# The memory's input normed and turned in each group's back, seven path buffers, another merge order

## The chip, the cores and the metric

The kernel runs on one core of one Trainium2 chip. The metric is the device time of one execution in microseconds; the time before is the median of three runs. Engines are named as in the profile: PE is TensorE, DVE is VectorE, ACT is ScalarE, POOL is GpSimd, SP is the engine that issues most DMAs.

## The reference, cut to what matters

An audio tower over 32 sequences of 256 steps with 64 features. A strided depthwise convolution with a norm leaves 128 tokens a sequence. Then four pairs of an attention layer and a feed-forward layer follow, each added to the state h and each fed the layer-normed state:

```python
h = _L0_tok_ref(x, ...)                                   # tokens
h = h + _L0_attn_ref(_layernorm(h), ...)                  # linear attention
h = h + _L0_ffn_ref(_layernorm(h), ...)                   # mixture, 8 experts, top 2
h = h + _L1_attn_ref(_layernorm(h), ...)                  # softmax attention
h = h + _L1_ffn_ref(_layernorm(h), ...)                   # mixture, 8 experts, top 2
h = h + _L2_attn_ref(_layernorm(h), ...)                  # 8 heads, gated
h = h + _L2_ffn_ref(_layernorm(h), ...)                   # tree of depth 7, 255 nodes
h = h + _L3_attn_ref(_layernorm(h), ...)                  # 8 heads, masked, no softmax
h = h + _L3_ffn_ref(_layernorm(h), ...)                   # memory: product keys, attention
```

The change is about the last line's `_layernorm(h)`: mean and variance over the 64 features of a token, no scale and no shift. The last layer needs it with the features on the partitions.

## The kernel before, in words

The 32 sequences are worked in 8 groups of four (512 tokens). A group has a front (tokens, attention 0, mixture 0, attention 1, mixture 1, attention 2: lines 318 to 916) and a back (the tree, `layer2_tree`, line 1028, and `layer3_attention`, line 1320). The kernel runs the front of group 0 alone beside the loading of the tree's weights; then a loop of 7 turns, each the front of group g+1 merged with the back of group g; then the back of group 7 alone. Between turns all engines meet at a barrier, and the semaphores are cleared.

Each layer is a generator per engine. It yields a due time between its steps. Inside the loop the due times aren't used: for each engine a string `ORDER` says, letter by letter, whether the next step is one of the front (f) or of the back (b). So each engine's queue has one fixed order, and an instruction that waits holds up all that stands behind it on its engine, of either stream. Where a stage has one stream only, or no order, the steps follow in the order of the program or of their due times.

The tree's back keeps products of a token's normed state and its turn bits ("paths") in `m.path`: 16 places for the first levels and then a ring of `CHUNK_RING` buffers of 4 places each. VectorE makes a chunk (line 1265, one product of path and turn bit), TensorE multiplies it by weights (line 1086), and before a buffer is written again VectorE waits until TensorE has used it. The first levels go by line 1278 and line 1271, and the turn bits come from lines 1292 to 1302.

The end of the front is attention 2: for 8 turns of heads it computes scores (line 785), their maximum (880, 881), exponentials (841), the scaled values (888, 891) and the mix (797); then the gate (897), the projection (812) and the last add (914), which writes the back's state for the next turn of the loop. The end of the back is attention 3: queries (1345), values (1357), Omega (1364), its mask (1417), the products (1377) and the add into `h_all` (1423).

After the loop's phase its buffers are given up, and the phase of the memory begins. A short block loads the selectors. Then a loop over the 8 groups runs `layer3_input`: VectorE copies the group's state out of `h_all` (line 1449), takes moments (265 to 270), ScalarE the root (283), VectorE scales (277), TensorE turns (296, each transpose twice, to both halves of the partitions), ScalarE copies the high half-precision part to `input_all` (1444), and VectorE subtracts it for the low part (1454). A barrier ends each turn. Then come `first_front` (its first DMA is line 1897), four turns of `some_units` and `last_back`.

Of the kernel before, what the change touches and what calls it, by code (L numbers as in the profile page):

```python
# [42 lines left out]
BASE = TREE_DEPTH - 3  # L43
RUNS = 2 ** BASE // RUN
SUBSETS = ((4,), (4, 5), (4, 5, 6), (4, 6), (5,), (5, 6), (6,))
CHUNK_RING = 8
WPIECE = 32
HEADS = 8
KEYS = 64
# [173 lines left out]
def chain_of(eng, sem):  # L223

    count = [0]

    def link(ins):
        count[0] += 1
        ins.then_inc(sem, 1)
        eng.wait_ge(sem, count[0])  # L230
    return link
# [1197 lines left out]
def layer3_input(nc, m, g):  # L1429

    s = m.back_stream
    norm = Norm(m, s, "l3i", s.h, s.n, s.nT, split=True)
    own = m.sem("l3i_dve")
    mine = m.input_all[:, bass.ts(g, TOK)]
    with nc.Block() as block:
        @block.tensor
        def _(pe):
            norm.pe_turn_twice(pe)

        @block.scalar  # L1440
        def _(a):
            norm.act_root(a)
            a.wait_ge(norm.inps, 1)
            a.copy(mine, m.ps[:, 0, :]).then_inc(norm.high, 1)

        @block.vector
        def _(v):
            link = chain_of(v, own)
            link(v.tensor_copy(s.h[:].rearrange("p b f -> p (b f)"), m.h_all[:, bass.ts(g, GS * F)]))
            norm.dve_moments(v, link)  # L1450
            norm.dve_scale(v, link).then_inc(norm.normed, 1)
            v.wait_ge(norm.high, 1)
            low = m.input_all[F:128, bass.ts(g, TOK)]
            v.tensor_tensor(low, m.ps[F:128, 0, :], low, ALU.subtract).then_inc(norm.low, 1)
            v.wait_ge(norm.low, 1)

ORDER = {
    "tensor":  # L1460
        "bbbbbbfbbbbbbbbbbfbfffbbbbfbfbbbbbfbbffbbbbbfbfbffbfbbffbffbfffbbbbfbfbfbbbfbfbbbbbbbfbbfbfbfbfbffbf"
        "fffffffffffffffffffbbbbfbbbbbfbfffbfffffbfbbffbbbffbbffbbbbbbbbbbbbffbbbffbbbfffbfb",
    "scalar":
        "bbbbbbfbbbbbbbffbfbbfbbbfbbfffbbffffffffffffffbbfffffffffbbffbbbffbffbffbbfbbfbbbbfbfbbfbf",
    "vector":
        "bbfffbbbbfbbbbfbfbfbfbfbbbbffbbbfffbfbfbfbfbbbbbbbfbfbffbffbfbbbbfbbfbbffbfffbbbbffbfbffffffffffffff"
        "bbffbffffffbffbbffbbffbbbbffbbbbbbfffbfffbffbf",
}

FRONT = ((0, layer0_tokens), (13.5, layer0_attention), (32, layer0_mixture), (57, layer1_attention), (76, layer1_mixture),  # L1470
         (113, layer2_attention))
BACK = ((0, layer2_tree), (98, layer3_attention))
WEIGHTS = ((0, tree_weights),)
LAST = 1000

# [635 lines left out]
def audio_tower(nc, win, pack, tree_w2, head, table, sel, wide, out, last=True, groups=GROUPS, heads=HEADS):  # L2111
    with ExitStack() as ctx:
# [22 lines left out]
        m.dram = {"win": win, "table": table, "head": head, "tree_w2": tree_w2}  # L2135
        m.ps = ctx.enter_context(nc.psum_tensor("ps", [128, BANKS, 512], F32))
        m.h_all = sb(ctx, "h_all", [128, SEQS * F])
        m.back_stream = Stream(ctx, nc, "back")
        m.ident16 = sb(ctx, "ident16", [128, 128], F16)
        cols = pack_columns()  # L2140
# [6 lines left out]
        with ExitStack() as phase:  # L2147
            sems_of = phase
            m.front_stream = Stream(phase, nc, "front")
            m.n2 = sb(phase, "n2", [128, GS, F])  # L2150
            m.small = sb(phase, "small", [128, 64])
            m.gate = sb(phase, "gate", [128, 4, GS, EXPERTS])
            m.l2max = sb(phase, "l2max", [128, 2, 16])
            m.l2sum = sb(phase, "l2sum", [128, 2, 16])
            m.weights16 = sb(phase, "weights16", [128, GS, 2 * EXPERTS], F16)
            m.weightsT = sb(phase, "weightsT", [2 * EXPERTS, TOK], F16)
            m.twice8 = sb(phase, "twice8", [2 * EXPERTS, EXPERTS], F16)
            m.of_pairs = sb(phase, "of_pairs", [2 * EXPERTS, EXPERTS, F], F16)
# [12 lines left out]
            m.level_gate = sb(phase, "level_gate", [128, TREE_DEPTH + 1, GS])  # L2171
            m.product = sb(phase, "product", [128, 2, TOK])
            m.gated = sb(phase, "gated", [128, 2, GS, F])


            paths = 2 ** BASE + CHUNK_RING * RUN
            m.path = sb(phase, "path", [128, paths, TOK], F16)
            m.shared = m.path[:].rearrange("p n t -> p (n t)").bitcast(F32)
            m.tree = m.shared[:, (paths - 12) * TOK // 2:].rearrange("p (i b n) -> p i b n", i=3, b=GS)
            by_bank = m.shared[:, 8 * TOK:14 * TOK].rearrange("p (k c) -> p k c", k=6)  # L2180
            m.omega, m.evals = by_bank[:, 0:4], by_bank[:, 4:6]

            with ExitStack() as loading:
                sems_of = loading
                load_weights(nc, m, pack, wide)
                nc.all_engine_barrier(sems_to_clear=used())
            sems.clear()
            sems_of = phase

            layers = lambda which, g: [(start, layer(nc, m, g)) for start, layer in which]  # L2190
            group(nc, layers(FRONT, 0), layers(WEIGHTS, 0), by_order=False)
            nc.all_engine_barrier(sems_to_clear=used())
            with nc.Fori(0, groups - 1) as g:
                group(nc, layers(FRONT, g + 1), layers(BACK, g))
                nc.all_engine_barrier(sems_to_clear=used())
            group(nc, [], layers(BACK, groups - 1))

            with nc.Block() as block:
                @block.sync
                def _(sp):  # L2200
                    sp.wait_ge(m.window_loaded, 16)

        if last:
            sems.clear()
            with ExitStack() as phase:
                sems_of = phase
                m.input_all = sb(phase, "input_all", [128, SEQS * T], F16)
                m.table = sb(phase, "table", [128, TABLES, CHUNKS * 2 * F])
                m.front = sb(phase, "front", [128, 256])
                m.scaled = sb(phase, "scaled", [128, 128])  # L2210
# [33 lines left out]
                with nc.Block() as block:  # L2244
# [6 lines left out]
                    def _(v):  # L2251
                        v.memset(m.shift[:, 0:1], -SHIFT)
                        v.memset(m.shift[:, 1:2], SHIFT)
                with nc.Fori(0, groups) as g:
                    layer3_input(nc, m, g)
                    nc.all_engine_barrier(sems_to_clear=used())
                lay = Memory3(m, groups, heads)
                first_front(nc, m, lay)
                nc.all_engine_barrier(sems_to_clear=used())
# [25 lines left out]
```

## Time and profile before

| | us |
|---|---|
| median of three runs | 4413.57 |
| lowest, highest | 4393.71, 4414.66 |
| the profiled execution | 4398.33 |
| its span, first to last instruction | 4396.3 |
| PE busy in the span | 4006.3 (91%) |
| DVE busy | 3168.6 (72%) |
| ACT busy | 2189.5 (50%) |
| POOL busy | 128.4 (3%) |

The stages can be read off the timeline: loading to 22.0, the first front with the tree's weights to 214.7, seven merged turns to 1548.85, the last back to 1667.15, the selectors and the inputs to 1735.45, the first front of the memory to 1766, and the units of the memory to the end. The mean granted clock of TensorE is 0.937 of full speed. A matmul's end is modelled, so a busy PE isn't PE at its peak.

### The profile page before, as it was taken

Reading aid. Unit: us, or ns where it says so; the run is one execution under the profiler, and the core shown is the slowest. Engines: PE = TensorE matmul, PEld = TensorE weight load, DVE = VectorE, ACT = ScalarE, POOL = GpSimd, SP = SyncE. Lnnn points to the kernel's source line nnn. Section 1 sums busy time; section 2 is a strip of 40 time slices with the busy share of each in tenths; the row PEclk is TensorE's granted clock in tenths of the full one; section 3 lists DMA queues with packets and bytes.
Section 4 is the critical chain, followed back from the end, with each engine's and each line's share of the span. In section 5 each row is a group of like instructions: output and inputs, shape, how many; then the busy total and the mean of one; then the engine's idle time right before and its main releaser. Section 6 shows DMA issues by size and latency. Waiting matters only on the chain. (4 is left out here: it accounts for less than half of the span.)

```text
span 4396.3 us, 54234 instructions
## 1 busy us (share of the span) xinstructions
PE 4006.3 (91%) x18144; PEld 2218.1 (50%) x18144; DVE 3168.6 (72%) x8796; ACT 2189.5 (50%) x3717; POOL 128.4 (3%) x268
## 2 busy tenths in 40 slices
PE   3697989889798983999999999999999999999998
PEld 2455555555555552455555455554455554555554
DVE  5376676657667654777777777877877777777786
ACT  3244344344434421555555555555555555555554
POOL 0000000000000000000000000000000000000000
PEclk9887989789798985999999999999999999999999
DMA  4000000000000000000000000000000000000000
GB/s 117 6 1 7 1 7 1 7 7 1 7 1 7 1 7 24 24 5 5 24 4 3 26 4 5 24 4 5 24 4 5 24 5 4 24 5 4 24 5 12
DMA packets 23345, 51.79 MB, mean 12 GB/s; under 512 B 10880, under 2 KB 19328, under 8 KB 20608
## 3 DMA queue, kind: packets, MB, share of 16 engines
q1 hardware_dynamic: 22896, 46.15, 3.5%
q8 instruction: 162, 2.65, 0.3%
q10 hardware_dynamic: 144, 1.82, 0.1%
q14 instruction: 143, 1.17, 0.1%
HBM read 46.91 MB, written 1.05 MB: 11 GB/s over the span
## 5 line engine op out<-in xcount | busy, mean ns | idle before, releaser
L1644 PE MATMUL ps<-wts,table 128*128 128x512 f32 x4096 | 1929.4, 594 | 0.0
L1718 ACT ACTIVATE exps<-ps,shift 128x1024 f32<-128x1024 f32 x1024 | 1140.1, 1114 | 1084.6 <-PE ps L1630 1084.6
L1763 DVE SCALAR_TENSOR_TENSOR wts<-ps,exps 128x1024 f32<-128x1024 f32 x1024 | 1254.0, 1225 | 544.1 <-issue 175.8
L1644 PEld LDWEIGHTS ps<-wts,table 128*128 128x128 f32 x4096 | 781.1, 191 | 643.5 <-issue 497.6
L1630 PE MATMUL ps<-mixes,sel 128*128 128x512 f16 x2048 | 615.9, 383 | 26.8 <-issue 14.1
L1086 PE MATMUL ps<-path,tree_w 128*128 128x512 f16 x2040 | 483.9, 387 | 17.9 <-DVE path L1271 16.8
L1630 PEld LDWEIGHTS ps<-mixes,sel 128*128 128x128 f16 x2048 | 185.7, 100 | 354.2 <-issue 312.1
L1086 PEld LDWEIGHTS ps<-path,tree_w 128*128 128x128 f16 x2040 | 198.9, 100 | 251.7 <-issue 20.3
L1265 DVE TENSOR_TENSOR path<-path,turn 128x2048 f16<-128x2048 f16 x224 | 267.9, 1222 | 43.9 <-PE ps L1086 39.8
L614 DVE TENSOR_TENSOR room<-room,ps 128x512 f32<-128x512 f32 x96 | 66.1, 688 | 144.4 <-PE ps L503 144.3
L1740 POOL COPY x<-input_all 128x512 f16<-128x512 f16 x66 | 40.3, 611 | 3735.5 <-PE ps L1584 1794.4
L1703 ACT COPY mixes<-ps 128x1024 f16<-128x1024 f16 x130 | 130.5, 1004 | 3.8 <-PE ps L1606 3.7
L508 PE MATMUL ps<-packed,room 128*128 128x64 f32 x768 | 130.0, 329 | 0.0
L841 ACT ACTIVATE room<-ps,l2max 128x128 f32<-128x128 f32 x256 | 90.4, 373 | 79.3 <-DVE l2max L881 79.3
L508 PEld LDWEIGHTS ps<-packed,room 128*128 128x128 f32 x768 | 117.7, 237 | 22.1 <-issue 22.1
L283 ACT ACTIVATE front_std<-front_var 128x4 f32<-128x4 f32 x56 | 11.6, 207 | 220.9 <-DVE front_var L270 220.8
L1606 PEld LDWEIGHTS ps<-ident,split 128*128 128x128 f16 x1040 | 69.6, 99 | 85.0 <-issue 73.0
L564 ACT ACTIVATE room<-ps,packed 128x512 f32<-128x512 f32 x96 | 66.2, 689 | 90.2 <-PE ps L496 90.1
L1779 DVE MATCH_REPLACE8 rest<-top,sc 128x64 f32<-128x64 f32 x528 | 104.4, 209 | 0.0
L1726 ACT ACTIVATE probs<-msk,amax 128x128 f32<-128x128 f32 x260 | 102.6, 399 | 1.3 <-DVE amax L1875 1.3
L880 DVE TENSOR_REDUCE l2max<-ps 128x4 f32<-128x512 f32 x64 | 44.1, 690 | 81.9 <-PE ps L785 81.4
L1606 PE MATMUL ps<-ident,split 128*128 128x128 f16 x1040 | 80.0, 220 | 11.6 <-DVE split L1848 11.6
(276 smaller groups left out, 4855.7 us busy)
## 6 DMA issues: line engine op xcount, KB each, us to landing
table<-table_dram SPq DMA_DIRECT2D x9, 2048.0 KB, 7.7
front<-head_dram SPq DMA_DIRECT2D x66, 128.0 KB, 2.1
path<-tree_w_dram SPq DMA_DIRECT2D x16, 512.0 KB, 8.4
room<-win_dram SPq DMA_DIRECT2D x9, 640.0 KB, 4.0
path<-wide_dram SPq DMA_DIRECT2D x1, 1920.0 KB, 11.8
packed<-pack_dram ACTq DMA_DIRECT2D x1, 1774.0 KB, 11.9
wo<-head_dram SPq DMA_DIRECT2D x64, 16.0 KB, 2.0
out_dram<-h_all SPq DMA_DIRECT2D x1, 1024.0 KB, 6.2
```

The costliest lines, as they stand in the source:

```text
L508: last = pe.matmul(m.ps[:, 2, b * F:(b + 1) * F], act[:, u, b * T:(b + 1) * T], w2[:, u * F:(u + 1) * F], start=False, stop=u == units - 1 ...
L841: a.activation(pr[:, r, b, k, :], m.ps[:, score_bank(i), c * T:(c + 1) * T], ACT.Exp, bias=m.l2max[:, pair, 4 * r + c:4 * r + c + 1], scal ...
L1086: return pe.matmul(m.ps[:, bank[d], :], m.tree_w[:, place, :], m.path[:, path, :], start=first, stop=last)
L1265: ins = v.tensor_tensor(m.path[:, slots(kind, level, at), :], m.path[:, parents, :], spread(m.turn[:, level[-1], :], 1, n), ALU.mult)
L1606: last = pe.transpose(out[:, (i * GS + b) * T:(i * GS + b + 1) * T], m.split16[:, 2 * pair + i, b, :], m.ident16[:])
L1630: ins = pe.matmul(m.ps[:, c % 4, :], m.sel[:, e * 128:(e + 1) * 128], m.mixes[:, u % 2, c // SELECTORS, :], start=True, stop=True)
L1644: pe.matmul(m.ps[:, 4 + u % 2, :], m.table[:, table, c * 128:(c + 1) * 128], m.wts[:, (u * CHUNKS + c) % RING, :], start=c == 0, stop=c == ...
L1703: a.copy(m.mixes[:, q, 2 * pair:2 * pair + 2, :].rearrange("p i t -> p (i t)"), m.ps[:, 6, :].bitcast(F16)).then_inc(s["mixes"], 1)
L1718: a.activation(m.exps[:, at, :].rearrange("p k t -> p (k t)"), m.ps[:, at, :].rearrange("p k t -> p (k t)"), ACT.Exp, bias=m.shift[:, 0:1] ...
L1726: a.activation(m.probs3[:, at], m.msk[:, at], ACT.Exp, bias=m.amax[:, b:b + 1], scale=F ** -0.5, accum_out=m.asum[:, b:b + 1]).then_inc(s[ ...
L1763: v.scalar_tensor_tensor(flat(m.wts[:, at, :]), flat(m.ps[:, sums, :]), 0.0, flat(m.exps[:, sums, :]), ALU.is_ge, ALU.mult).then_inc(s["we ...
L1779: last = v.match_replace(out=m.rest[:, i, :], in_to_replace=m.top[:, i, 0:8], in_values=self.scores_by_half(q)[:, i, :], imm_value=LOWEST)
```

## The change

`layer3_input` becomes a layer of the back, a generator for each engine as the others are, and the third entry of `BACK`. It reads the group's state straight out of `h_all` (the copy goes), and it turns into PSUM bank 3, the back's own, instead of bank 0. `input_all` (8 KiB a partition) lives for the whole kernel, not for the memory's phase alone. The ring has 7 buffers, not 8, which frees 4 KiB a partition. The loop over the groups after the selectors goes. The first group's front and the tree's weights get semaphores of their own. All three strings of `ORDER` are new: they have one more step for TensorE, two for ScalarE and three for VectorE, and a good part of the other steps change places, above all in the first 30 steps (the token layer and attention 0 of the front against the tree's turn bits) and in the last 50 (attention 2 against attention 3).

Where the new strings put the new layer's steps: on VectorE "moments" after the add into `h_all` and ahead of the scaling of the values of turn 8, "scale" after that scaling and ahead of the last gate, and the subtraction ahead of the last add. On ScalarE the root and the copy are the last two steps. On TensorE the turn stands after the last mix and ahead of the projection (812).

```diff
-CHUNK_RING = 8
+CHUNK_RING = 7
@@ def layer3_input(nc, m, g):
     s = m.back_stream
-    norm = Norm(m, s, "l3i", s.h, s.n, s.nT, split=True)
+    state = m.h_all[:, bass.ts(g, GS * F)].rearrange("p (b f) -> p b f", b=GS)
+    norm = Norm(m, s, "l3i", state, s.n, s.nT, bank=3, split=True)
...
+    def tensor(pe):
+        yield 5
+        norm.pe_turn_twice(pe)
+
+    def scalar(a):
+        yield 2
+        norm.act_root(a)
+        yield 6.5
+        a.wait_ge(norm.inps, 1)
+        a.copy(m.input_all[:, bass.ts(g, TOK)], m.ps[:, 3, :]).then_inc(norm.high, 1)
+
+    def vector(v):
+        link = chain_of(v, own)
+        yield 0
+        norm.dve_moments(v, link)
+        yield 3.3
+        norm.dve_scale(v, link).then_inc(norm.normed, 1)
+        yield 8
+        v.wait_ge(norm.high, 1)
+        low = m.input_all[F:128, bass.ts(g, TOK)]
+        link(v.tensor_tensor(low, m.ps[F:128, 3, :], low, ALU.subtract))
...
 ORDER = {
     "tensor":
-        "bbbbbbfbbbbbbbbbbfbfffbbbbfbfbbbbbfbbffbbbbbfbfbffbfbbffbffbfffbbbbfbfbfbbbfbfbbbbbbbfbbfbfbfbfbffbf"
-        "fffffffffffffffffffbbbbfbbbbbfbfffbfffffbfbbffbbbffbbffbbbbbbbbbbbbffbbbffbbbfffbfb",
+        "bbfbbbbbbbbbfbbfffbbbbfbbbfbbbbbbbfbbffbbbbbfbfbffbfbffbffbfffbbbbbfbfbfbbbfbbfbbbbbbfbbfbfbfbfbffbf"
+        "fbffffffffffffffffffbbbbbbbbfbffbffbbbfffbbffbbfbffbbbbbbbbbffbbbbffbbbffbbffbbfffbf",
     "scalar":
-        "bbbbbbfbbbbbbbffbfbbfbbbfbbfffbbffffffffffffffbbfffffffffbbffbbbffbffbffbbfbbfbbbbfbfbbfbf",
+        "bbbbfbbbfbbbfbbfbbfbbbbfbbbfffbfbfffffffffffffbbffffffffbbfbbbffbffbffbbbbbffbfbbbfbbfbfffbb",
     "vector":
-        "bbfffbbbbfbbbbfbfbfbfbfbbbbffbbbfffbfbfbfbfbbbbbbbfbfbffbffbfbbbbfbbfbbffbfffbbbbffbfbffffffffffffff"
-        "bbffbffffffbffbbffbbffbbbbffbbbbbbfffbfffbffbf",
+        "bfbfffbfbfbfbfbbbfbfbbbbbfbfbbbbfbfbffbbfbffbbbbbbbfbfbffffbfbbbbbfbbfbbbffffbfbbbffbfbbffffffffffffbb"
+        "fbfffbfbbfffffbbbffbbbfbbbbfbbffffbfffbfffbbfbfbf",
 }
-BACK = ((0, layer2_tree), (98, layer3_attention))
+BACK = ((0, layer2_tree), (98, layer3_attention), (135, layer3_input))
...
-                with nc.Fori(0, groups) as g:
-                    layer3_input(nc, m, g)
-                    nc.all_engine_barrier(sems_to_clear=used())
```

## Rows read from the trace of the kernel before

**Rows 1.** The timeline, the first input: start, duration, engine, line, operation, tiles, [idle before].

```profile
1671.44 0.29 DVE L1449 COPY back_h<-h_all 128x256 f32 x1 [3.26 <-PEq L2244]
1671.77 0.60 DVE L265 BATCH_NORM_STATS2 back_stats<-back_h 128x6 f32<-128x64 f32 x4
...
1673.03 0.20 ACT L283 ACTIVATE back_std<-back_var 128x4 f32<-128x4 f32 x1 [10.09 <-DVE back_var L270]
...
1674.53 1.97 PE L296 MATMUL ps<-packed,back_n 128*64 128x128 f32 x16 [7.83 <-DVE back_n L277]
...
1677.38 0.69 DVE L1454 TENSOR_TENSOR input_all<-ps,input_all 64x512 f32 x1 [2.91 <-ACT input_all L1444]
...
1735.45 0.34 SPq L1897 DMA_DIRECT2D front<-head_dram  x1
```

**Rows 2.** Two merged turns: stretch, its us, busy by engine, PEclk, DMA share, GB/s.

```profile
402.85:589.67 186.82, 163.56 (x979) 103.49 (x979) 128.96 (x345) 78.99 (x195) 0.00 (x0) 0.89 0.02 5
...
781.41:979.38 197.97, 174.87 (x979) 111.67 (x979) 128.96 (x345) 79.00 (x195) 0.00 (x0) 0.84 0.01 4
```

**Rows 3.** Line 914, the front's last add of each group: durations in ns, first and last start.

```profile
L914 DVE TENSOR_TENSOR back_h<-front_h,ps x8: 420/420/421, 214.3 to 1548.4; 128x256 f32<-128x256 f32 x8
```

**Rows 4.** The timeline, the end of the first merged turn.

```profile
392.73 1.15 PE L785 MATMUL ps<-room 32*128 32x128 f32 x8
...
394.25 1.89 PE L1377 MATMUL ps<-path 128*128 128x64 f32 x16
...
395.89 0.37 ACT L841 ACTIVATE room<-ps,l2max 128x128 f32<-128x128 f32 x1
396.08 2.00 PE L797 MATMUL ps<-room 128*32 128x128 f32 x24
...
396.61 0.29 DVE L891 TENSOR_TENSOR room<-room,small 128x128 f32<-128x128 f32 x1
...
398.00 1.10 PE L1377 MATMUL ps<-path 128*128 128x64 f32 x8
...
398.94 1.98 PE L812 MATMUL ps<-packed,room 128*128 128x64 f32 x16
...
400.76 1.06 PE L1377 MATMUL ps<-path 128*128 128x64 f32 x8
...
402.43 0.42 DVE L914 TENSOR_TENSOR back_h<-front_h,ps 128x256 f32<-128x256 f32 x1
```

**Rows 5.** Waits of PE in the second merged turn: us in total, times, longest.

```profile
PE ps L288 <- DVE back_n L277: 8.9, 1, 8.9
PE ps L1081 <- ACT turn L1209: 3.9, 3, 3.3
PE ps L1086 <- DVE path L1271: 2.4, 1, 2.4
...
PE ps L1345 <- DVE back_split L308: 1.9, 1, 1.9
PE ps L745 <- DVE front_split L308: 1.6, 1, 1.6
```

**Rows 6.** The timeline, the start of the third merged turn on VectorE.

```profile
594.39 0.60 DVE L265 BATCH_NORM_STATS2 back_stats<-back_h 128x6 f32<-128x64 f32 x4 [4.72 <-issue]
...
597.29 1.48 DVE L328 TENSOR_TENSOR room<-room,packed 128x1280 f32<-128x1280 f32 x1
...
605.82 0.16 DVE L1302 TENSOR_REDUCE turns<-path 128x4 f16<-128x4 f32 x1
...
614.09 0.42 DVE L360 SCALAR_TENSOR_TENSOR front_h<-front_n,n 128x256 f32<-128x256 f32 x1
```

**Rows 7.** The timeline, a table load of ScalarE and what follows it.

```profile
606.33 1.28 ACT L1205 ACT_TABLE_LOAD   x1
607.62 1.06 ACT L1205 ACTIVATE path<-path 128x1024 f32<-128x1024 f32 x1
```

**Rows 8.** Line 1265: what VectorE waited for ahead of it, us in total, times.

```profile
  PE ps L1086: 39.8, 27
```

More of the change, by code:

```diff
@@ L1431, in layer3_input @@
     s = m.back_stream
-    norm = Norm(m, s, "l3i", s.h, s.n, s.nT, split=True)
+    state = m.h_all[:, bass.ts(g, GS * F)].rearrange("p (b f) -> p b f", b=GS)
+    norm = Norm(m, s, "l3i", state, s.n, s.nT, bank=3, split=True)
     own = m.sem("l3i_dve")
[L1434 to L1455, printed above, removed]
+    def tensor(pe):
+        yield 5
+        norm.pe_turn_twice(pe)
@@ L1459 @@
+    return Programs(tensor, scalar, vector)
 ORDER = {
     "tensor":
-        "bbbbbbfbbbbbbbbbbfbfffbbbbfbfbbbbbfbbffbbbbbfbfbffbfbbffbffbfffbbbbfbfbfbbbfbfbbbbbbbfbbfbfbfbfbffbf"
-        "fffffffffffffffffffbbbbfbbbbbfbfffbfffffbfbbffbbbffbbffbbbbbbbbbbbbffbbbffbbbfffbfb",
+        "bbfbbbbbbbbbfbbfffbbbbfbbbfbbbbbbbfbbffbbbbbfbfbffbfbffbffbfffbbbbbfbfbfbbbfbbfbbbbbbfbbfbfbfbfbffbf"
+        "fbffffffffffffffffffbbbbbbbbfbffbffbbbfffbbffbbfbffbbbbbbbbbffbbbbffbbbffbbffbbfffbf",
     "scalar":
-        "bbbbbbfbbbbbbbffbfbbfbbbfbbfffbbffffffffffffffbbfffffffffbbffbbbffbffbffbbfbbfbbbbfbfbbfbf",
+        "bbbbfbbbfbbbfbbfbbfbbbbfbbbfffbfbfffffffffffffbbffffffffbbfbbbffbffbffbbbbbffbfbbbfbbfbfffbb",
@@ L1465 @@
     "vector":
-        "bbfffbbbbfbbbbfbfbfbfbfbbbbffbbbfffbfbfbfbfbbbbbbbfbfbffbffbfbbbbfbbfbbffbfffbbbbffbfbffffffffffffff"
-        "bbffbffffffbffbbffbbffbbbbffbbbbbbfffbfffbffbf",
+        "bfbfffbfbfbfbbbfbfbbbbbfbfbbbbfbfbffbbfbffbbbbbbbfbfbffffbfbbbbbfbbfbbbffffbfbbbffbfbbffffffffffffbb"
+        "fbfffbfbbfffffbbbffbbbfbbbbfbbffffbfffbfffbbfbfbf",
 }
@@ L2137, in audio_tower @@
         m.h_all = sb(ctx, "h_all", [128, SEQS * F])
+        m.input_all = sb(ctx, "input_all", [128, SEQS * T], F16)
         m.back_stream = Stream(ctx, nc, "back")
@@ L2187, in audio_tower @@
             sems.clear()
+            layers = lambda which, g: [(start, layer(nc, m, g)) for start, layer in which]
+            with ExitStack() as first:
+                sems_of = first
+                group(nc, layers(FRONT, 0), layers(WEIGHTS, 0), by_order=False)
+                nc.all_engine_barrier(sems_to_clear=used())
+            sems.clear()
             sems_of = phase
-            layers = lambda which, g: [(start, layer(nc, m, g)) for start, layer in which]
-            group(nc, layers(FRONT, 0), layers(WEIGHTS, 0), by_order=False)
-            nc.all_engine_barrier(sems_to_clear=used())
             with nc.Fori(0, groups - 1) as g:
@@ L2206, in audio_tower @@
                 sems_of = phase
-                m.input_all = sb(phase, "input_all", [128, SEQS * T], F16)
                 m.table = sb(phase, "table", [128, TABLES, CHUNKS * 2 * F])
@@ L2253, in _ @@
                         v.memset(m.shift[:, 1:2], SHIFT)
-                with nc.Fori(0, groups) as g:
-                    layer3_input(nc, m, g)
-                    nc.all_engine_barrier(sems_to_clear=used())
                 lay = Memory3(m, groups, heads)
```

## The prediction

> **What bounds the kernel now.** I read four views in this order: the busy time by stage, the timeline around the stage that the change takes out, the timeline and the waits of one turn of the merged loop, and the table loads. The stage that goes (the memory's inputs, one group after the other) is nearly empty: TensorE works in it for 2 us of each 8 us turn, and every instruction waits for the one before it [rows 1]. The merged loop, where the new layer goes, is TensorE's: a turn is some 187 to 198 us, of which TensorE is busy 164 to 175 [rows 2]. The reader is to see in these two rows that the same 979 matmuls take 186.8 us at a mean granted clock of 0.89 and 198.0 us at 0.84: the clock's share alone moves a turn by 11 us. From the end of the first group's front to that of the last merged turn are 1548.4 - 214.3 = 1334.1 us for 7 turns, 190.6 us each [rows 3]. The stage of the last layer's units, far longer, is not touched.
>
> The sums stand against the profiled execution, 4398.33 us (span 4396.3, 2.0 us around it). The three runs have a median of 4413.57, which is 15 us above it, and reach from 4393.71 to 4414.66.
>
> **The stage that is removed.** Its first copy starts at 1671.44, and the first DMA of the next block (the first units' front) is issued at 1735.45 [rows 1]. The first input's block is reached after the selector block's end, and so will the first front be: what lies between, 64.0 us (8 turns of 8.0 us with their barriers), goes. None of it lay beside other work. Bounds: 1 us either way for the block's edge. The next block's matmuls run at half clock now; that they start sooner may change this by an us or two, counted as nothing.
>
> **The input of the last group.** There no front runs beside it. From the moments' start at 1671.77 to the end of the last subtraction, 1677.38 + 0.69, are 6.3 us; the copy of the state ahead of them (0.3 us) is gone, as the norm now reads the state in place [rows 1]. The square root finds its table loaded, as it does in the rows (no load ahead of 1673.03). Added: 6.3 us.
>
> **The seven inputs inside the merged loop.** The new order puts the turn (16 rows of matmul, 1.97 us [rows 1]) between the front's last mix and its last projection, and the moments between the scaling of its values 7 and 8. I replay the end of a turn [rows 4] in the new order. The last scores end at 393.88. TensorE then has the attention's last eight products (two passes each, 1.89 us, as at 394.25), to 395.8; the add to the state follows at 396.0 to 396.4, the moments take 1.26 us (1671.77 to 1673.03 [rows 1]), to 397.6. The last exponentials end at 396.26, so the scaling of the last values, ready at 396.4 today, is queued behind the moments and ends at about 398.2; it was 396.9. TensorE, done with two mixes at 397.1, waits 1.1 us for it and mixes until 398.9. The square root is there by 397.9 (a table load of 1.28 us after the last exponential, beside the moments). VectorE scales the norm until 399.4 (1.2 us), TensorE turns until 401.4 after a wait of 0.5 us, then projects (1.98 us) to 403.4; the copy and the subtraction of the input lie beside that. The last add ends at 403.85, where it was 402.85. On top, the order has moved products of the back that stood after these scores to before them: the half-step of Omega and the two groups at 398.00 and 400.76 less their overlaps, 2.4 us, which now delay the scores in a TensorE that is dense there. Together +3.4 us: 2.0 us for the turn and 1.6 us of new waits, less 0.2 at the end. Behind the waiting turn is only the projection, and for that the last add waits. Bounds per turn: 0 if the chain fits into waits that I do not see, and 7.6 us (6.3 and a table load) if none of it is hidden.
>
> What the reordering takes away in the same half of a turn: TensorE waits 1.9 us for the back's split and 1.6 us for the front's [rows 5]. The new order puts the back's turn into the front's wait and two projections of the front ahead of the back's. I take half of the 3.5 us, -1.7; bounds 0 and -3.5.
>
> The reordering of a turn's start moves work both ways. Before, the tree's first turn bits are there 11.6 us after the first moments; the new order puts the window's multiplication (1.5 us) ahead of the norm's scale and the token layer's last steps, of which the last ends only at 614.51, ahead of the bits [rows 6]. By the same durations I get the first bits at 16.3 us, 4.7 us later, while the front's first attention comes 2.3 us sooner. TensorE gets the front's first products into its waits there (3.9 and 2.4 us [rows 5]). At the end of that attention's output I find TensorE within 0.4 us of where it was. So 0; bounds -6.3 (both waits filled) and +4.7.
>
> The table loads: a load is 1.28 us and the next activation begins as it ends (606.33 + 1.28 = 607.61, and 607.62) [rows 7]. The late order joins three roots into one stretch, which saves a load or two, and the new root adds one, beside other work. The Trainium skill (ScalarE: Activation LUTs, What ACT_TABLE_LOAD costs) puts a switch at about 2.66 us, as it adds a drain to a load of 1.28. These rows show the load and no drain behind it. By that page the new root would come, as an estimate, 1.4 us later in each of seven turns, and with it the turn and the end: about 10 us more than my sum.
>
> Seven path buffers: VectorE already waits for a free one, 39.8 us in 27 of its 224 products over the kernel [rows 8], and TensorE's waits name that line nowhere [rows 5]: VectorE is ahead, and one buffer less only makes it wait earlier. It also stands then before the front's work queued behind it; the order has been moved by one product for that, so I take 0. Bounds: 0 and one product late (1.22 us) per group, 10 us in all.
>
> The separate semaphores of the first stage and the place of the buffers issue no work: 0.
>
> **Sum.** -64.0 + 6.3 + 7 x (3.4 - 1.7 + 0) = -64.0 + 6.3 + 11.9 = -45.8 us, so 4352.5 us on the profiled execution's scale. The executions of the kernel before lie at 4393.7, 4398.3, 4413.6 and 4414.7, mean 4405, which is 7 us over the profiled one; I predict 4358 us.
>
> **The rivals.**
> A. The turns lose nothing: the chain at the end is hidden, and the waits of the start and the splits go as well, some -4 us a turn. For it: besides the loop's edge (8.9 us) TensorE has 9.8 us of waits in a turn [rows 5]. Against: the replayed end has two new waits. -64.0 + 6.3 - 28 = -85.7, about 4318 us. Chance 0.19.
> B. Nothing of the new layer is hidden: 7 x 7.6 = +53, in sum -4.5, about 4400 us, no change; the waits only move from the stage into the turns. For it: the layer is a chain, and it starts 6 us from the end. Against: the front's last mix and projection fill TensorE in that time [rows 4]. Chance 0.12.
> C. Slower: the start of a turn. If the tree's bits come 4.7 us later with nothing for TensorE to do, the half clock at the start lasts longer too: the two turns of rows 2 differ by 11.2 us for 0.05 of mean clock, so about 5 us for 0.025. With 3.4 us at the end, 13 us a turn, 7 x 13 = 92, against 57.7 gained: +34, about 4440 us. It decides from 8.2 us a turn (57.7 / 7). For it: 4.7 us of delay stands in the order; against: the front's products are put just there. Chance 0.05.
> D. The new root costs a second load's time (1.28 us [rows 7]) on the path in each turn: 7 x 1.28 = 9, 4367 us. For it: the moments end only at 397.6, just as the load does, so any more of it delays the turn; against: no row shows more than the load. Chance 0.04.
>
> **How the numbers follow.** My case has 0.60, with its own range of 4330 to 4388: 7 turns by 4 us each way. The range for 8 in 10 is 4314 to 4402: it takes in A and B, and the clock, which alone moves a turn by up to 11 us. Half a per cent of the median is 22 us, about what a measurement of this kernel can tell from no change; faster means under 4391.5. My case, A and D lie there nearly whole, and a tenth of B: 0.84. B's rest and the upper edge of my case: 0.11. C: 0.05.
>
> **What would show it.** The input stage is gone, and the first DMA of the first front is issued some 11 us after the last group's last add to the state. From the last front add of the first group to that of the seventh turn are 7 x 192.3 us (7 x 190.6 if all is hidden, 7 x 198 in B). At the end of a turn the front's last mix waits about 1 us behind the moments, and the turn stands directly ahead of the projection. TensorE still never waits for a product of path and turn bits. The prediction is wrong if a turn is over 198 us or under 187 on average, or if TensorE's new waits lie at a turn's start.

## The result, and the profile after

The changed kernel takes 4391.1 us (median), the kernel before 4408.5: a ratio of 0.9961 (95% interval 0.9947 to 0.9975). The gain is 17 us, 0.4%: small, but the interval excludes no change. 46 us were forecast, and a time of 4358 us. The profiled execution took 4387.90 us, its span is 11.1 us shorter than that of before. Its page, the first lines:

```profile
span 4385.2 us, 53959 instructions
...
PE 4039.9 (92%) x18144; PEld 2230.0 (51%) x18144; DVE 3164.3 (72%) x8788; ACT 2178.0 (50%) x3709; POOL 127.5 (3%) x268
...
PEclk9887989788887987999999999999999999999999
```

TensorE issues the same 18144 matmuls and is busy 33.6 us longer (4006.3 before): a first sign that some of them ran at the lower clock (PE's busy time is modelled, so it is no more than a sign).

The timeline around the stage that is gone, which answers to [rows 1]: the last group's add to the state, its norm, turn and input, then the first DMA of the units' front.

```profile
1713.61 0.42 DVE L1423 TENSOR_TENSOR h_all<-back_h,ps 128x256 f32<-128x256 f32 x1 [2.66 <-PE ps L1377]
1714.06 0.60 DVE L265 BATCH_NORM_STATS2 back_stats<-h_all 128x6 f32<-128x64 f32 x4
...
1716.81 1.98 PE L296 MATMUL ps<-packed,back_n 128*64 128x128 f32 x16 [3.24 <-DVE back_n L277]
...
1719.45 0.69 DVE L1456 TENSOR_TENSOR input_all<-ps,input_all 64x512 f16<-64x512 f32 x1 [2.69 <-ACT input_all L1445]
...
1724.08 0.34 SPq L1900 DMA_DIRECT2D front<-head_dram  x1
```

From the add to that DMA are 10.05 us; before, they were 68.30 (from 1667.15). So 58.3 us are gone, where 57.7 were forecast. They were given back in the merged turns. Two of these, by windows (to compare with [rows 2]), and line 914, which ends each ([rows 3]):

```profile
410.76:605.56 194.80, 171.43 (x995) 107.99 (x995) 131.54 (x361) 78.39 (x196) 0.00 (x0) 0.87 0.02 4
605.56:803.09 197.53, 174.31 (x995) 109.19 (x995) 131.71 (x360) 78.62 (x196) 0.00 (x0) 0.85 0.01 4
```

```profile
L914 DVE TENSOR_TENSOR back_h<-front_h,ps x8: 420/421/422, 213.9 to 1595.2; 128x256 f32<-128x256 f32 x8
```

(1595.2 - 213.9) / 7 = 197.3 us a turn, 6.7 more than the 190.6 of before. 7 x 6.73 = 47.1, less 58.3: -11.2, the difference of the spans. The whole miss lies in the turns.

**Where in a turn.** The times here are the starts of the same lines, counted from the start of the line 914 ahead of the turn, each the median over seven turns. The tree's first turn bits come at 21.4 us (16.6 before), the front's first attention at 28.2 (31.3 before), the experts of the first mixture (line 496) at 52.5 (48.4): 4.1 us late. It stays so through both mixtures (the end of the second: 136.0 against 131.5). The last scores start 6.3 us late and line 914 6.4. Medians of single places don't add up to a turn; means do. By the means the 6.7 us are 3.0 up to the experts, 0.5 in the mixtures (to the last product of line 508) and 3.2 from there to line 914. (The mean start of before, 49.2 us, holds one turn with 56.5; that is why 3.0 and not 4.1.) TensorE's waits in the third merged turn, which answer to [rows 5] (us in total, times, longest):

```profile
PE ps L288 <- DVE back_n L277: 9.2, 1, 9.2
PE ps L1081 <- DVE turns L1302: 5.0, 3, 4.0
...
PE ps L296 <- DVE n L857: 1.9, 1, 1.9
PE ps L365 <- DVE small L342: 1.5, 1, 1.5
PE ps L1345 <- DVE path L1409: 1.3, 1, 1.3
PE ps L1081 <- ACT turn L1209: 0.7, 1, 0.7
```

The view of [rows 5] has one more row of the start:

```profile
PE ps L1081 <- DVE turns L1302: 2.1, 1, 2.1
```

The waits at the start are the rows of lines 288, 1081, 1086 and 365. They are 16.4 us together in the changed kernel (9.2, 5.0, 1.5, 0.7) and 17.3 before (8.9, 3.9, 2.4, 2.1). So TensorE does not wait longer there. What has changed is what TensorE does behind them. First the front's first products in this turn, then the same lines in the second merged turn of before (start, duration):

```profile
633.78 1.97 PE L388 MATMUL ps<-front_nT,packed 64*64 64x512 f32 x2
635.54 1.91 PE L389 MATMUL ps<-front_nT,packed 64*64 64x512 f32 x2
637.38 1.97 PE L392 MATMUL ps<-packed,front_nT 65*128 65x64 f32 x8
639.28 2.07 PE L398 MATMUL ps<-room 64*128 64x128 f32 x8
```

```profile
433.75 1.07 PE L388 MATMUL ps<-front_nT,packed 64*64 64x512 f32 x2
434.66 1.02 PE L389 MATMUL ps<-front_nT,packed 64*64 64x512 f32 x2
435.61 1.10 PE L392 MATMUL ps<-packed,front_nT 65*128 65x64 f32 x8
436.64 1.16 PE L398 MATMUL ps<-room 64*128 64x128 f32 x8
```

The new order has brought them 3 us nearer to the turn's start, and there the granted clock is at its lower level (PEclk 0.50 until 38 to 39 us into the turn; before, until 28 to 32 in six turns of seven). The products of these four lines take 7.6 us in place of 4.0. VectorE waits for them, in the same turn:

```profile
639.39 0.42 DVE L439 COPY room<-ps 128x256 f32<-128x256 f32 x1 [2.88 <-PE ps L392]
...
646.70 1.23 DVE L1271 TENSOR_TENSOR path<-path 128x2048 f16<-128x2048 f16 x1 [1.89 <-PE ps L1086]
647.84 0.41 DVE L446 TENSOR_TENSOR front_h<-front_h,ps 128x256 f32<-128x256 f32 x1
```

The end of the second merged turn, which answers to [rows 4]:

```profile
599.40 1.28 ACT L283 ACT_TABLE_LOAD   x1
...
600.77 0.20 ACT L283 ACTIVATE back_std<-back_var 128x4 f32<-128x4 f32 x1
...
601.20 1.06 PE L797 MATMUL ps<-room 128*32 128x128 f32 x8 [0.90 <-DVE room L891]
602.43 1.09 PE L296 MATMUL ps<-packed,back_n 128*64 128x128 f32 x16 [0.17 <-DVE back_n L277]
603.45 2.00 PE L812 MATMUL ps<-packed,room 128*128 128x64 f32 x16
```

The new layer stands where it was meant to: one wait of 0.90 us, one of 0.17, and a turn of 1.09 us.

### The profile page after: what moved, and what is told of

Read it like the earlier page. It is cut to its first block and busy times, and to the rows that moved or that the text cites. A ratio compares the mean times of both kernels' runs of the same rounds, so it can differ in the third digit from the quotient of the medians.

```text
span 4385.2 us, 53959 instructions
## 1 busy us (share of the span) xinstructions
PE 4039.9 (92%) x18144; PEld 2230.0 (51%) x18144; DVE 3164.3 (72%) x8788; ACT 2178.0 (50%) x3709; POOL 127.5 (3%) x268
## 5 line engine op out<-in xcount | busy, mean ns | idle before, releaser
L1265 DVE TENSOR_TENSOR path<-path,turn 128x2048 f16<-128x2048 f16 x224 | 268.3, 1222 | 43.5 <-PE ps L1086 38.4
L1224 ACT ACTIVATE product<-ps 128x512 f32<-128x512 f32 x64 | 37.3, 596 | 155.0 <-PE ps L1086 154.9
L797 PE MATMUL ps<-room 128*32 128x128 f32 x512 | 74.2, 309 | 22.4 <-DVE room L891 22.0
```

The source lines that it names most:

```text
L797: last = pe.matmul(m.ps[32 * r:32 * r + 32, 0, (2 * k + b) * T:(2 * k + b + 1) * T], values[:, 2 * pair + b, col:col + D2], pr[:, r, b, k, ...
L1265: ins = v.tensor_tensor(m.path[:, slots(kind, level, at), :], m.path[:, parents, :], spread(m.turn[:, level[-1], :], 1, n), ALU.mult)
```

## The experiments

The table has all runs. Its columns: path buffers, order (old is that of before, new that of the changed kernel; input: whether its steps are in the turn), median, ratio to the kernel before on the same chip with its 95% interval, and from the profiled execution the mean merged turn and the half clock in one, within 62 us of its start and later (the granted clock in stretches of half a microsecond; a us at 1.2 GHz counts as one).

| run | buffers, order, input | median | ratio | turn | half clock |
|---|---|---|---|---|---|
| before | 8, old, no | 4408.5 | 1 | 190.6 | 31.7 + 17.0 |
| after | 7, new, yes | 4391.1 | 0.9961 (0.9947 to 0.9975) | 197.3 | 37.5 + 20.9 |
| e1b_new_start | 8, new start, no | 4430.8 | 1.0036 (1.0013 to 1.0059) | 194.6 | 38.5 + 19.0 |
| e4_ring7 | 7, old, no | 4451.0 | 1.0078 (1.0047 to 1.0110) | 197.6 | 30.2 + 23.9 |
| e3_order_only | 7, new, no | 4449.4 | 1.0079 (1.0054 to 1.0105) | 198.2 | 37.5 + 24.9 |
| e2_old_order | 7, old, at the very end | 4456.5 | 1.0120 (1.0068 to 1.0173) | 205.8 | 47.2 + 17.6 |
| e7_old_but_end | 7, old, new end | 4430.2 | 1.0058 (1.0033 to 1.0083) | 203.2 | 33.6 + 22.9 |
| e7f_fill | the same, filled | 4488.0 | 1.0189 (1.0144 to 1.0234) | 211.1 | 41.0 + 20.5 |
| e1_old_start | 7, new but start, yes | 4394.6 | 0.9953 (0.9933 to 0.9973) | 198.8 | 39.0 + 23.4 |
| e5_fill | as after, filled early | 4382.5 | 0.9947 (0.9927 to 0.9966) | 196.4 | 26.8 + 19.0 |
| e6_tanh_first | as after, tanh first | 4374.8 | 0.9931 (0.9908 to 0.9954) | 195.0 | 37.5 + 15.1 |
| e9_norm_first | as after, norm first | 4399.8 | 0.9961 (0.9933 to 0.9990) | 198.8 | 37.0 + 20.9 |
| e10_old_start_tanh | e1 and e6 | 4385.7 | 0.9945 (0.9920 to 0.9970) | 195.9 | 33.6 + 23.9 |
| e8_fill_bits | as after, filled late | 4362.3 | 0.9883 (0.9850 to 0.9917) | 193.5 | 20.0 + 21.4 |
| e12_both | e8 and e6 | 4362.5 | 0.9894 (0.9857 to 0.9930) | 194.0 | 17.6 + 23.4 |
| e13_before_fill | as before, filled late | 4408.3 | 1.0002 (0.9973 to 1.0032) | 190.6 | 26.8 + 13.6 |

**The order or the input?** First the start alone, put back in the changed kernel (e1) and put into the kernel before (e1b, the same lines exchanged the other way):

```diff
-        "bbfbbbbbbbbbfbbfffbbbbfbbbfbbbbbbbfbbffbbbbbfbfbffbfbffbffbfffbbbbbfbfbfbbbfbbfbbbbbbfbbfbfbfbfbffbf"
+        "bbbbbbfbbbbbbbbbbfbfffbbbbfbfbbbbbfbbffbbbbbfbfbffbfbffbffbfffbbbbbfbfbfbbbfbbfbbbbbbfbbfbfbfbfbffbf"
...
-        "bbbbfbbbfbbbfbbfbbfbbbbfbbbfffbfbfffffffffffffbbffffffffbbfbbbffbffbffbbbbbffbfbbbfbbfbfffbb",
+        "bbbbbbfbbbbbbbffbfbbfbbbfbbfffbfbfffffffffffffbbffffffffbbfbbbffbffbffbbbbbffbfbbbfbbfbfffbb",
...
-        "bfbfffbfbfbfbbbfbfbbbbbfbfbbbbfbfbffbbfbffbbbbbbbfbfbffffbfbbbbbfbbfbbbffffbfbbbffbfbbffffffffffffbb"
+        "bbfffbbbbfbbbbfbfbfbfbfbbbbffbbbffffbbfbffbbbbbbbfbfbffffbfbbbbbfbbfbbbffffbfbbbffbfbbffffffffffffbb"
```

(The line of VectorE that is taken out here is the changed kernel's as it ran; in the change as quoted above it has two letters too many, an fb near its start.)

> The changed kernel, with the order of a turn's start (the first 34, 25 and 34 steps of TensorE, ScalarE and VectorE) put back as it was before; the input's layer and the rest of the new order stay. Theory S (the new start costs about 4 us a turn: the tree's first turn bits come 4.9 us later, the half clock lasts some 4 us longer): merged turns fall from 197.3 to about 193.2 us, and the whole by 7 x 4.1 = 29 us against the changed kernel, to about 4360 us. Rival N (the order of the start is neutral, the new layer's own work is what the turns pay): turns stay at 197 us, the whole at about 4390 us.

> The kernel before (separate input stage, eight path buffers), with the new order of a turn's start alone. Theory S: merged turns of about 190.6 + 4.1 = 194.7 us, 29 us slower than the kernel before. Rival N: 190.6 us, no difference.

By itself the new start costs the kernel before 4.0 us a turn: theory S holds there, with the mixture's experts at 52.5 us as in the changed kernel. Taken out of the changed kernel it gives nothing back: the experts are at 49.0 us again, but three of seven turns had half clock until 52 to 56 us (202 to 205 us), and by the medians the later half of a turn lost what the start had gained (the last scores start 0.4 us later than in the changed kernel). So S is the place, not yet the cause.

The order without the input, and the input with the old order:

> The kernel before (separate input stage), with seven path buffers and the whole new order, without the input's steps in it. If the order is what the turns pay (theory S, with some 2 us more at the second attention): turns of 196 to 197 us and a whole 40 to 45 us above the kernel before. If the input's own work pays (rival N): turns of 190.6 us and no difference. If both: between.

```diff
-CHUNK_RING = 8
+CHUNK_RING = 7
...
-        "fffffffffffffffffffbbbbfbbbbbfbfffbfffffbfbbffbbbffbbffbbbbbbbbbbbbffbbbffbbbfffbfb",
+        "fbffffffffffffffffffbbbbbbbbfbffbffbbbfffbbffbbfbffbbbbbbbbbffbbbbffbbbffbbffbbffff",
...
```

This is the kernel before with the changed kernel's order without its letters for the input. Its turns are as long as those of the changed kernel (198.2 and 197.3). So the order, with its seven buffers, costs most of the 6.7 us, and rival N falls. The input isn't free, though: from the end of the last scores to the end of line 914 a turn takes 7.53 us in e3 and 9.07 in the changed kernel, 1.5 us for the input. The length of the whole turns doesn't show it, as e3 has 4 us more half clock in their later part.

> The changed kernel, with the merged order of before and the input's steps put behind everything else, so that its chain is wholly exposed at the end of each turn. By the rows, the chain is about 6.3 us (less about 0.9, as the turn takes 1.1 us at full clock, plus a table load of 1.28): turns of 190.6 + 6 to 7 = 197 us, total about that of the changed kernel: then the new order as a whole has hidden nothing net. If the new order is worth what it was forecast to be, this is 4 to 6 us a turn, some 35 us, slower than the changed kernel.

```diff
-        "fffffffffffffffffffbbbbfbbbbbfbfffbfffffbfbbffbbbffbbffbbbbbbbbbbbbffbbbffbbbfffbfb",
+        "fffffffffffffffffffbbbbfbbbbbfbfffbfffffbfbbffbbbffbbffbbbbbbbbbbbbffbbbffbbbfffbfbb",
...
-        "bbffbffffffbffbbffbbffbbbbffbbbbbbfffbfffbffbf",
+        "bbffbffffffbffbbffbbffbbbbffbbbbbbfffbfffbffbfbbb",
```

(Against the order of before; ScalarE's line gets two b.) 15 us a turn, not 6 to 7: too much for the input alone. (Four of its seven turns have half clock of 44 to 61 us at the start.) The next run, the old order with room for the input at the end, says the same:

> The changed kernel, with the order of before in everything but the end of a turn: there the last two products of the back are pulled ahead of the front's last two mixes, and the input's steps stand where the changed kernel has them. If the reordering of the start and the middle, not the input, is what the turns pay: 190.6 us + 2 to 3.4 us for the input = about 193 us a turn, and 4350 to 4370 us in all. If the input pays it at any place (rival N): 196 us or more, about 4385 us.

```diff
-        "fffffffffffffffffffbbbbfbbbbbfbfffbfffffbfbbffbbbffbbffbbbbbbbbbbbbffbbbffbbbfffbfb",
+        "fffffffffffffffffffbbbbfbbbbbfbfffbfffffbfbbffbbbffbbffbbbbbbbbbbbbffbbbffbbbfbbffbf",
...
-        "bbffbffffffbffbbffbbffbbbbffbbbbbbfffbfffbffbf",
+        "bbffbffffffbffbbffbbffbbbbffbbbbbbfffbfbffbbfbfbf",
```

203.2 us, and the first mixture's add (line 617) is 6.6 us late (76.8 us into the turn, 70.2 before), far ahead of the steps that were moved; just ahead of that mixture the two kernels are within 0.1 us. Up to there only the number of buffers differs. So the buffers alone, one constant:

> The kernel before, with seven path buffers in place of eight and nothing else changed. The run with the old order but for the end (seven buffers, 203 us a turn) reaches the first mixture's end 6.6 us later in a turn than the kernel before, ahead of any step that differs but the number of buffers. Theory R (under the old order the eighth buffer is worth some 6 us a turn, as VectorE waits for a free one with the front's steps queued behind it): turns of about 197 us, 40 to 50 us in all. The prediction's claim (0, at most 1.2 us a group): turns of 190.6 to 191.8 us.

Theory R holds: 7.0 us a turn, 43 us in all. VectorE's waits ahead of line 1265, which answer to [rows 8]; first this run, then the changed kernel:

```profile
  PE ps L1086: 126.8, 78
```

```profile
  PE ps L1086: 38.4, 29
```

Under the old order the lost buffer makes VectorE wait 87 us more, the front's steps behind it. Under the new one it does not. That is what the reordering of the middle is worth, and e1, which has it with the old start, waits 38.4 us too. The input's price under the old order, against e4: in e2 its chain stands behind line 914 and the next turn's first bits come 6.3 us later (22.8 us, 16.5 in e4), as the prediction has the bare chain; in e7 the end of a turn is 3.4 us longer (12.32 us from the end of the last scores, 8.96 in e4). By the mean turns it is 8.3 and 5.7 us, as four and two of seven turns keep the lower clock for long at their start.

**Why the new start is slow: the clock or VectorE?** Filling matmuls, whose results nobody reads, went into TensorE's waits:

```diff
+        def fill(bank, n):
+            for _ in range(n if MERGED[0] else 0):
+                pe.matmul(m.ps[:, bank, :], m.ident16[:], m.tree_w[:, 0:4, :].rearrange("p k f -> p (k f)"), start=True, stop=True)
...
+        fill(6, 20)
         norm.pe_turn(pe)
...
+            fill(4, 10 if d == 0 else 0)
             pe.wait_ge(bit, d + 1)
```

> The changed kernel, with matmuls that compute nothing needed (512 columns each, into banks that are free then) in two waits of TensorE at a merged turn's start: 20 ahead of the wait for the tree's norm (9.1 us long), 10 ahead of that for the first turn bits (4.0 us). Theory K (of the 6.7 us that a turn has grown, some 4.9 are granted clock: 58.5 us of half clock a turn in place of 48.8, the rest, 1.9 us, the input and the order): with the waits filled the half clock at the start (37.5 us a turn) ends sooner or does not come, and a turn falls by 3 to 6 us, to 191 to 194. Rival V (VectorE's chain sets the start, the clock only follows it): turns stay at 197 us, or grow by up to 2 us where the filling outlasts the wait.

The fillings outlast the first wait by 3.8 us, and the tree's first bits still come at 21.4 us, the experts at 52.4. Half clock at the start fell by 10.7 us a turn and the start did not get shorter. K in that form falls: half clock over a stretch in which TensorE waits anyway cost nothing here. The Trainium skill (TensorE: Matmul & The Clock Gate, HAM oscillation) prices time at half rate at half of it; by that, as an estimate, the 10.7 us were worth 5.3 us a turn. This run does not agree (197.3 to 196.4 in all, and no change up to the experts), so here the rule is an upper bound. In the timeline one sees why nothing was settled yet; the fillings (line 1150) and the front's first products:

```profile
614.87 7.33 PE L1150 MATMUL ps<-tree_w,ident 128*128 128x512 f16 x20 [5.85 <-issue]
...
625.74 2.32 PE L1150 MATMUL ps<-tree_w,ident 128*128 128x512 f16 x10
...
637.29 1.97 PE L388 MATMUL ps<-front_nT,packed 64*64 64x512 f32 x2
```

The clock had risen and fallen again, and line 388 still took 1.97 us. The same filling in e7's kernel (18 and 6) made it worse:

> The kernel of the run before this one (old order but for the end), with the filling matmuls at the start (18 ahead of the norm's turn, 6 ahead of the first turn bits). Theory K: the half clock of the start (27 to 31 us, in some turns 48 to 55) falls, the turns that keep it to 50 us vanish, and the mean turn is 3 to 6 us below that of the run before this one; rival V: the same turns as there, or up to 2 us more.

There the half clock at the start grew to 41.0 us in every turn (up to 11 us of it, and again from 21 to 55), and the experts came 12 us later than in e7. The first bits are only 1.0 us later; most of the delay arises behind them, in the front's first attention, which now runs at the lower clock (the front's first add is 9.8 us later). So a filling can move the half clock to where it costs. Then the filling moved to where TensorE waits for the turn bits, up to the products in question:

```diff
-            pe.wait_ge(bit, d + 1)
...
+            for _ in range((8 if d == 0 else 2) if MERGED[0] else 0):
+                pe.matmul(m.ps[:, 4 + d % 2, :], m.ident16[:], m.tree_w[:, 0:4, :].rearrange("p k f -> p (k f)"), start=True, stop=True)
+            pe.wait_ge(bit, d + 1)
```

> The changed kernel, with matmuls that compute nothing needed in TensorE's waits for the tree's turn bits (8 ahead of the first bit, 2 ahead of each of the other six), so that TensorE is busier until the front's first products. The earlier filling ended before those products, and they ran at half clock all the same. Theory K2 (the half clock over the front's first products, 28 to 38 us into a turn, makes VectorE wait 2.9 and 2.0 us and costs the turn): at full clock these products take 4 us in place of 8, and turns fall by 3 to 4 us, to about 193.5 us. Rival V (the order on VectorE alone): no change, or up to 2 us more.

The third merged turn (line 1080 is the filling):

```profile
613.19 3.62 PE L1080 MATMUL ps<-tree_w,ident 128*128 128x512 f16 x8
...
623.73 1.07 PE L388 MATMUL ps<-front_nT,packed 64*64 64x512 f32 x2
624.64 1.02 PE L389 MATMUL ps<-front_nT,packed 64*64 64x512 f32 x2
625.58 1.10 PE L392 MATMUL ps<-packed,front_nT 65*128 65x64 f32 x8
626.62 1.16 PE L398 MATMUL ps<-room 64*128 64x128 f32 x8
```

```profile
626.73 0.42 DVE L439 COPY room<-ps 128x256 f32<-128x256 f32 x1
...
633.76 0.41 DVE L446 TENSOR_TENSOR front_h<-front_h,ps 128x256 f32<-128x256 f32 x1
```

K2 holds. VectorE's order and the arrival of the first bits (21.4 us) are as in the changed kernel; the products run at the full level, VectorE's wait of 2.88 us is gone, the front's first add is at 38.0 us of the turn (42.4 in the changed kernel, 41.2 before), the experts at 48.2. By the means 4.0 us are gained up to the experts and 0.2 lost behind them. The turn is 193.5 us; that this is the forecast to the digit is luck, as the first turn is 187.0 and the other six are 194.5 to 194.8. The whole is 4362.3 us, 46 us under the kernel before on the same chip and, with e12, the shortest of all runs.

The rival on VectorE was tried by moving two products of the path behind the front's norm:

```diff
-        "bfbfffbfbfbfbbbfbfbbbbbfbfbbbbfbfbffbbfbffbbbbbbbfbfbffffbfbbbbbfbbfbbbffffbfbbbffbfbbffffffffffffbb"
+        "bfbfffbfbfbfbbbfbfbbbbbfbfbbbbfffbbfbbfbffbbbbbbbfbfbffffbfbbbbbfbbfbbbffffbfbbbffbfbbffffffffffffbb"
```

> The changed kernel, with two products of the path (1.23 us each) that the new order puts between the front's first add and the scale of its next norm moved behind that scale, on VectorE only. Theory V (VectorE's order sets the front's first mixture): the mixture starts 2.2 us sooner and turns fall by about 2 us, to 195 us. Rival K2 (the half clock, not the order): less than 0.5 us.

No gain (198.8 us): the norm then waits 2.57 us for ScalarE's root, and the experts start at 53.4 us. Theory V falls in this form. And was the half clock a cost before the change too? The same filling as in e8, in the kernel before:

> The kernel before (separate input stage, eight buffers, old order), with the same filling ahead of the turn bits. If the half clock over the front's first products is a cost of the new order (before, these products start 31 us into a turn, most of them as the clock rises): less than 1.5 us a turn, from the turns whose half clock lasts longer. If it cost the kernel before as well: 3 to 4 us a turn, 21 to 28 us in all, and the filling is a gain of its own that says nothing of the change.

Nothing in all (1.0002, turns of 190.6). The mean hides two kinds: five turns of 187.7 us and two of 198 with half clock until 51 and 55 us. The five are shorter than most turns of before (191 to 192) by a shorter half clock in the second attention, not by the start. For up to the experts, the stretch in question, the filling brings 0.5 us by the median (47.9 us into the turn, 48.4 before), where it brought the changed kernel 4.4. (In the mean over all seven turns the two long ones, against one before, outweigh this.) So the half clock over the front's first products is a cost that the new order has brought.

**The second attention.** In ScalarE's order the back's root stands ahead of the front's tanh. Exchanged:

```diff
-        "bbbbfbbbfbbbfbbfbbfbbbbfbbbfffbfbfffffffffffffbbffffffffbbfbbbffbffbffbbbbbffbfbbbfbbfbfffbb",
+        "bbbbfbbbfbbbfbbfbbfbbbbfbbbfffbfbfffffffffffffbbffffffffbbfbbbfffbfbffbbbbbffbfbbbfbbfbfffbb",
```

> The changed kernel, with one pair of ScalarE's steps exchanged: the attention's tanh ahead of the back's square root, as before the change. Theory Q (the tanh queued behind the root and its table load starts the second attention 2 us later): turns of about 195.3 us, 14 us less in all. Rival: TensorE waits there for another engine anyway, no difference.

> The changed kernel with both the old order of a turn's start and the tanh ahead of the back's root. If the two are independent, this is the kernel with the old start less 2.4 us a turn: about 196.4 us on average by its 198.8, and 191 to 192 in the turns without the long half clock at the start (in three of seven it lasted to 55 us). About 4378 us, no better than the tanh alone (4375 us).

> The changed kernel with the filling ahead of the turn bits and with the tanh ahead of the back's root. If the two causes are independent: 197.3 - 3.8 - 2.4 = 191.1 us a turn, and about 4362 - 7 x 2.4 = 4345 us; then they account for the miss (the prediction had 192.3 us a turn and 4358 us). If one hides behind the other: 193 to 194 us, about 4360 us.

Alone the exchange gave 2.4 us a turn, about as expected, and with the old start about what the sum said (195.9 us a turn, 196.4 expected; the whole 4385.7, 4378 expected). But with the filling it gives nothing (194.0 and 193.5), and the trace says why theory Q is wrong. Of e8, then e12, the tanh and the second projection behind it:

```profile
739.85 1.02 ACT L826 ACTIVATE room<-ps 128x1024 f32<-128x1024 f32 x1
740.38 1.98 PE L296 MATMUL ps<-packed,n 128*64 128x128 f32 x16 [1.94 <-DVE n L857]
743.93 1.46 PE L745 MATMUL ps<-front_split,wide_weights 128*128 128x512 f16 x6 [0.16 <-DVE front_split L308]
```

```profile
740.37 1.02 ACT L826 ACTIVATE room<-ps 128x1024 f32<-128x1024 f32 x1 [0.67 <-PE ps L738]
742.26 1.97 PE L296 MATMUL ps<-packed,n 128*64 128x128 f32 x16 [1.93 <-DVE n L857]
745.81 1.45 PE L745 MATMUL ps<-front_split,wide_weights 128*128 128x512 f16 x6
```

(These turns start at 595.76 and 597.66.) The tanh has come 1.4 us forward, the projection starts 148.2 us into the turn in both: TensorE waits there for VectorE's norm, not for the tanh. In e6 it is the same: the tanh 3.5 us earlier, the projection 0.4. What e6 gained lies in the half clock of the later part (15.1 us in place of 20.9). Why it was shorter in that run and not in e12 (23.4) stays open.

What it costs there can be read. From the first projection of line 745 to the last scores TensorE idles only 2 to 3 us, and in the changed kernel this stretch takes 34.2 us where 3.4 of them are at half clock, 37.9 with 10.7 and 40.0 with 16.0. A straight line through the 112 merged turns of the 16 runs gives 0.46 us for each us at the lower clock. So the same clock that cost nothing over the waits of the start costs nearly half of its time where TensorE is dense.

## Why the prediction missed, step by step

- **The removed stage and the last input** (-64.0 + 6.3 = -57.7): right, -58.3. The last input's turn ran at the lower clock as in [rows 1].
- **The end of a turn** (+3.4): too large. The sum has 1.0 us of it behind the last scores and 2.4 us for products moved ahead of them. From the end of the last scores to the end of the last add it is 9.07 us, 8.97 before: +0.1. The waits were close (0.90 and 0.17; forecast 1.1 and 0.5); the turn's 1.97 us were read from a row at half clock and are 1.09 here. Against the same order without the input (e3) the input costs 1.5 us of the 3.4 forecast; in e7, whose old order has no such room, 3.4.
- **The splits' waits** (-1.7): no gain. Lines 1345 and 745 wait 1.3 us and at most 0.5, but a new wait of 1.9 us for the front's own norm stands ahead of them. With the moved products the sum has +0.7 from the second mixture to the last scores. At equal half clock it is some +2.1: 2.0 from the mixture's last product to line 745 (16.0 us against 14.0, each with some 2 us of half clock), 0.1 from there on (34.2 against 34.1, with 3.4). So the two steps, forecast at +1.7, are +2.2 by errors of opposite sign. The mean is +3.2, and the rest is of the size of the longer half clock of the later part (20.9 us against 17.0).
- **The start of a turn** (0, "TensorE within 0.4 us of where it was"): this is the step that failed, +4.1 us up to the experts by the median, +3.0 by the mean: 21 to 29 of the 35 us that the seven turns missed. The bits came 4.9 us late, as worked out (4.7), and the attention 3.1 us early (2.3). But its products were carried over at the durations that they have at 31 us into a turn. Moved ahead they fall into the half clock, and the gain in place was lost in speed: shown by e1b (the new start alone, +4.0 a turn), e8 (full clock over these products, -3.8) and e13 (the same filling before, 0 in all, -0.5 at the start). Rival C had the half clock, at 5 us, on the condition that TensorE has nothing to do there; it decides just when TensorE has something to do.
- **Seven buffers** (0): right for the order as it was changed (38.4 us of waits in place of 39.8), wrong as a price of the buffer: 43 us under the old order (e4). The prediction took the order as moved by one product for it; the reordering of the middle is what pays for the buffer. Whether the changed kernel would gain from an eighth was not run.
- **The table load** (1.28 us, no more): right; the root starts 0.09 us after the load's end (600.77 against 599.40 + 1.28). Rival D falls. The Trainium skill (ScalarE: Activation LUTs, What ACT_TABLE_LOAD costs) counts a drain on top; no row here shows one.
- **Its signs of being wrong** (turns over 198 or under 187 us, or new waits of TensorE at a turn's start): neither came. The turns are 197.3 us, and the waits at the start are 16.4 us in place of 17.3. The loss was in the durations of matmuls, which a list of waits doesn't show. Small slips of its sums changed nothing: 4405 less 45.8 is 4359, not 4358; 28 us each way of 4358 end at 4386, not 4388; and rival A's 9.8 us of waits leave out smaller rows of that view, which has 14.2.

The forecast's sum was -45.8 on the scale of the profiled execution. With the start mended (e8) the profiled execution is 38 us below that of before, by turns of 193.5 (192.3 forecast); that the medians differ by 46 is luck. Open: what moves the half clock in the later part of a turn (13.6 to 24.9 us), and why some turns with the old start keep the half clock for long.

## What to carry to other kernels

A product's duration belongs to the place where it was measured: before moving matmuls towards a turn's start, read the granted clock of the place that they go to. Ask whether the work that runs at half clock sets the end of anything; a stretch that only waits may stay slow, while one where TensorE was dense paid nearly half of its time at the lower clock. And price a lost buffer by its wait under the order that you would otherwise keep: an order changed in the same edit may already be what pays for it.

## What was not expected of the hardware

The granted clock also falls where TensorE is dense. In the second merged turn of before no gap of over 0.4 us lies between 28 and 142 us of the turn, and yet the mean clock of a window falls to 0.61, between the two levels (the columns of [rows 2]):

```profile
522.85:527.85 5.00, 5.00 (x36) 4.12 (x35) 2.75 (x4) 1.76 (x2) 0.00 (x0) 1.00 0.00 0
527.85:532.85 5.00, 5.00 (x23) 3.91 (x23) 2.06 (x10) 0.00 (x0) 0.00 (x0) 0.61 0.02 3
```

Ahead of it stands the second mixture's output, matmuls of 64 columns, eight in a row (line 508), with single ones of line 503 between. Every merged turn of every run has a fall between 120 and 151 us after its start.

One turn of the kernel before kept the lower clock at its start until 52 us, but for a few us (198.0 us, the fourth); in e1 three did. Such turns, with 40 us or more of half clock at the start and the experts at 56 us or later, are 9 of 42 in the runs with the old start (before, e1, e4, e7, e10, e13; e2 and e7f, which move or fill the start, are left out) and none of 56 in the eight with the new start. It fits that the changed kernel's 18 executions lie within 20 us and those of the kernel before within 41. The new start was slower in its usual turn, and steadier.
